# Second expert stage: shift and 1/std applied by VectorE to the down projection's result, W2 centred over its rows, output norm on ScalarE

**Trace summary.** One profiled execution on the slowest core, in us unless ns is written; L12 is line 12 of the kernel. 1 busy time (PEld: TensorE's weight loads), 2 busy tenths in 40 slices (PEclk: granted clock), 3 DMA queues, 4 the chain that ended last, 5 costly groups with the idle time before them and its releaser, 6 DMA issues.

```text
span 735.4 us, 17004 instructions
## 1 busy us (share of the span) xinstructions
PE 677.4 (92%) x4636; PEld 445.6 (61%) x4637; DVE 518.8 (71%) x1896; ACT 444.8 (60%) x1197; POOL 221.2 (30%) x365
## 2 busy tenths in 40 slices
PE   3899999998698999999999699999989999999996
PEld 1677777766455565665656366666665656656563
DVE  6586555558458798778787666666648788787885
ACT  2533343355345757667676687777857676766754
POOL 2617000057053017700000045555557782000000
PEclk9899999999799999999999999999999999999999
DMA  8961111112900001100000011111101100000011
GB/s 263 299 196 53 30 47 43 33 38 63 366 1 1 1 8 53 55 11 0 0 0 0 18 37 44 42 40 39 36 25 49 51 18 0 0 0 0 1 29 30
DMA packets 47566, 37.18 MB, mean 51 GB/s; under 512 B 4833, under 2 KB 41505, under 8 KB 47394
## 3 DMA queue, kind: packets, MB, share of 16 engines
q1 hardware_dynamic: 44450, 30.34, 13.8%
q0 software_dynamic: 3072, 6.30, 2.8%
HBM read 24.30 MB, written 12.32 MB: 50 GB/s over the span
## 4 chain that ended last, share of the span: by engine, by line
PE 66%; DVE 12%; ACT 8%; issue 7%; POOL 3%; DMA 2%; SPq 1%; DVEq 0%; ACTq 0%; POOLq 0%
PE bank L655 9%; PE bank L426 8%; PE bank L330 6%; PE bank L376 6%; PE bank L389 6%; PE bank L648 5%; PE bank L808 4%; PE bank L642 4%; PE bank L349 4%; PE bank L640 4%; PE bank L439 3%; ACT pr L496 3%; DVE prT L404 3%; PE bank L658 2%; POOL xn L1238 2%
## 5 line engine op out<-in xcount | busy, mean ns | idle before, releaser
L496 ACT ACTIVATE pr<-sm,nmax 128x128 f32<-128x128 f32 (+3 forms) x272 | 149.9, 553 | 121.3 <-DVE nmax L551 120.8
L551 DVE CUSTOM_DVE_ANT_0 sm<-bank,maskw 128x128 f32<-128x128 f32 (+3 forms) x272 | 122.5, 487 | 14.5 <-issue 11.6
L389 PE MATMUL bank<-ident,pr 128*128 128x128 f32 x680 | 109.2, 286 | 16.0 <-DVE prT L404 7.1
L389 PEld LDWEIGHTS bank<-ident,pr 128*128 128x128 f32 x680 | 74.4, 142 | 60.9 <-DVE nmax L551 34.1
L562 DVE TENSOR_SCALAR pr<-pr,rinv 128x128 f32<-128x128 f32 (+3 forms) x272 | 101.0, 411 | 5.1
L376 PE MATMUL bank<-kT,qT 64*64 64x128 f32 (+3 forms) x1024 | 100.2, 462 | 0.0
L655 PE MATMUL bank<-wreg,hT 128*128 (+1 forms) x624 | 83.1, 276 | 1.2 <-ACT ys L748 0.6
L655 PEld LDWEIGHTS bank<-wreg,hT 128*128 128x128 f32 x624 | 75.7, 192 | 1.8 <-issue 1.6
L426 PE MATMUL bank<-prT,vv 128*64 128x128 f32 (+3 forms) x512 | 76.0, 439 | 0.0
L648 PEld LDWEIGHTS bank<-ident,sm 128*128 128x128 f32 x312 | 35.2, 140 | 58.7 <-ACT sm L858 38.4
L426 PEld LDWEIGHTS bank<-prT,vv 128*64 128x64 f32 x512 | 35.3, 136 | 51.8 <-issue 47.3
(11 more groups left out here) (192 smaller groups left out, 1185.1 us busy)
## 6 DMA issues: line engine op xcount, KB each, us to landing
xs<-sorted SPq DMA_DIRECT2D x62, 64.0 KB, 1.7
made<-ys SPq DMA_DIRECT2D x62, 64.0 KB, 1.5
sorted<-zeros SPq DMA_DIRECT2D x1, 2560.0 KB, 15.4
wreg<-in_L_ffn_W_dram SPq DMA_DIRECT2D x1, 2048.0 KB, 9.5
wreg<-in_L_ffn_b_dram SPq DMA_DIRECT2D x1, 2048.0 KB, 13.9
wreg<-in_L_ffn_w_gate_dram SPq DMA_DIRECT2D x1, 1792.0 KB, 10.0
wreg<-in_L_ffn_w_up_dram SPq DMA_DIRECT2D x1, 1792.0 KB, 13.7
wreg<-in_L_ffn_w_down_dram SPq DMA_DIRECT2D x7, 256.0 KB, 6.5
```

The lines of the kernel that those rows point to most:

```text
L389: mm = nc.tensor.transpose(bank[4 + g % 2][:, at:at + P], pr[:, par, h, q_off(qt) + kt * P:q_off(qt) + (kt + 1) * P], ident[:, :])
L496: nc.scalar.activation(pr[:, par, h, q_off(qt):q_off(qt) + n], sm[:, qt % 2, h, 0:n], ACT.Exp, bias=nmax[:, par, c:c + 1], scale=-1.0, acc ...
L551: nc.vector.tensor_tensor_reduce(sm[:, qt % 2, h, 0:n], scores_at(qt, h), maskw[:, T - n:T], A.scale, 3e38, ALU.add, ALU.min, nmax[:, par, ...
```

**Old kernel.**

| | us |
|---|---|
| median of 3 runs | 738.19 |
| lowest, highest | 733.89, 739.34 |
| profiled execution, its span | 735.4 |
| TensorE busy | 677.4 (92%) |
| VectorE busy | 518.8 (71%) |
| ScalarE busy | 444.8 (60%) |
| GpSimd busy | 221.2 (30%) |

**Task.**

```python
h = jnp.einsum('td,edf->etf', xt, W1) + b1[:, None, :]      # f = 512
h = _layernorm(jax.nn.relu(h), g1, be1)
y = jnp.einsum('etf,efd->etd', h, W2) + b2[:, None, :]      # d = 128
y = _layernorm(jax.nn.relu(y), g2, be2)
out = jnp.einsum('te,etd->td', gate, y)                     # gate: 0 but for the best two
...
x = x + _L1_attn_ref(xn, ...) + _L1_ffn_ref(xn, ...)
```

**Change tried.** After the change the hidden rows go into the down projection without their normalisation. W2 (already multiplied by g1) is centred by subtracting its mean over the 512 rows, so that the mean of the hidden row drops out. VectorE multiplies the result by 1/std and adds the folded shift in one operation. The output's normalisation moves from two operations of GpSimd to one of ScalarE. The fold gives be1 and g1 products on all partitions, in four rounds through one PSUM bank.

```diff
@@ tiles in SBUF @@
-        shift_row = raw1_all[0:1, 2 * E * D:].rearrange("p (e d) -> p e d", e=E)
+        shift_rep = raw1_all[:, 2 * E * D:].rearrange("p (e d) -> p e d", e=E)
...
-        b2_row = hT[0:1, :, :, :].rearrange("p a c t -> p (a c t)")
+        mean_rep = hT[:, :, :, :].rearrange("p a c t -> p (a c) t")
...
+        yn = prT[:, 0, 0:2 * D].rearrange("p (a d) -> p a d", a=2)
...
-        hrs = sb("hrs", [P, 2, 2])
+        hrs = sb("hrs", [P, 4, 2])
@@ TensorE, expert stage @@
         def pe_hidden(pe, m, j, par):
-            pe.wait_ge(m.h, j + 1)
+            pe.wait_ge(m.h if m is M0 else m.relu, j + 1)
...
-        def pe_down(pe, m, j, par, weights, shift=None):
+        def pe_down(pe, m, j, par, weights):
             pe.wait_ge(m.hte, j + 1)
-            pe.wait_ge(m.ye if m is M0 else m.yr, j)
+            pe.wait_ge(m.ye if m is M0 else m.yz, j)
             for c in range(HC):
-                mm = nc.tensor.matmul(bank[5][:, 0:D], hT[:, par, c, :], weights(c), start=(c == 0),
-                                      stop=(c == HC - 1 and shift is None))
-            if shift is not None:
-                mm = nc.tensor.matmul(bank[5][:, 0:D], ones_f[:, :], shift, start=False, stop=True)
+                mm = nc.tensor.matmul(bank[5][:, 0:D], hT[:, par, c, :], weights(c), start=(c == 0), stop=(c == HC - 1))
             mm.then_inc(m.dn, 1)
@@ moe1_act: the hT copy now comes ahead of the Sqrt @@
                 if ok1(j + 2):
                     act.wait_ge(M1.add, j + 3)
+                    if not isinstance(j, int) or j >= 0:
+                        act.wait_ge(M1.ht, j + 1)
+                        act.wait_ge(M1.stat, j + 1)
                     nc.scalar.activation(hh[:, s, :], sg[:, s, :], ACT.Relu).then_inc(M1.relu, 1)
...
+                if ok1(j - 2):
+                    act.wait_ge(M1.sh, j - 1)
+                    if not isinstance(j, int) or j >= 4:
+                        act.wait_ge(M1.yg, j - 3)
+                    nc.scalar.activation(yn[:, s, :], yb[:, s, :], ACT.Identity, bias=hsh[:, s:s + 1],
+                                         scale=hrs[:, q, 1:2]).then_inc(M1.yn, 1)
                 if ok1(j - 1):
-                    act.wait_ge(M1.dn, j)
-                    if not isinstance(j, int) or j >= 3:
-                        act.wait_ge(M1.yg, j - 2)
-                    nc.scalar.activation(yb[:, 1 - s, :], bank[5][:, 0:D], ACT.Relu).then_inc(M1.yr, 1)
-                if ok1(j + 1):
-                    act.wait_ge(M1.sh, j + 2)
-                    v = hh[:, 1 - s, :]
-                    nc.scalar.activation(v, v, ACT.Identity, bias=hsh[:, s:s + 1], scale=hrs[:, s, 0:1]).then_inc(M1.h, 1)
+                    act.wait_ge(M1.yz, j)
+                    nc.scalar.activation(yb[:, 1 - s, :], yb[:, 1 - s, :], ACT.Relu).then_inc(M1.yr, 1)
@@ moe1_dve @@
                 e = expert_of(dve, j + 2) if ok1(j + 2) else None
+                e_out = expert_of(dve, j - 1) if ok1(j - 1) else None
...
                     dve.wait_ge(M1.sd, j + 2)
-                    nc.vector.reciprocal(hrs[:, s, :], hsd[:, s, :]).then_inc(M1.rst, 1)
+                    if not isinstance(j, int) or j >= 4:
+                        dve.wait_ge(M1.yn, j - 3)
+                    nc.vector.reciprocal(hrs[:, q, :], hsd[:, s, :]).then_inc(M1.rst, 1)
                     dve.wait_ge(M1.rst, j + 2)
-                if h:
-                    nc.vector.scalar_tensor_tensor(hsh[:, s:s + 1], hmv[:, s, 0, 0:1], -1.0, hrs[:, s, 0:1], ALU.mult,
+                if y:
+                    nc.vector.scalar_tensor_tensor(hsh[:, s:s + 1], hmv[:, s, 1, 0:1], -1.0, hrs[:, q, 1:2], ALU.mult,
                                                    ALU.mult).then_inc(M1.sh, 1)
+                if ok1(j - 1):
+                    dve.wait_ge(M1.dn, j)
+                    if not isinstance(j, int) or j >= 3:
+                        dve.wait_ge(M1.yn, j - 2)
+                    nc.vector.scalar_tensor_tensor(yb[:, 1 - s, :], bank[5][:, 0:D], hrs[:, (q + 2) % 4, 0:1],
+                                                   shift_rep[:, bass.ds(e_out, 1), :].rearrange("p a d -> p (a d)"),
+                                                   ALU.mult, ALU.add).then_inc(M1.yz, 1)
@@ moe1_pool @@
-                v = yb[:, s, :]
-                nc.gpsimd.tensor_tensor(v, v, hmv[:, s, 1, 0:1].broadcast_to([P, D]), ALU.subtract).then_inc(M1.ym, 1)
-                pool.wait_ge(M1.ym, j + 1)
-                nc.gpsimd.tensor_tensor(v, v, hrs[:, s, 1:2].broadcast_to([P, D]), ALU.mult).then_inc(M1.yn, 1)
...
-                nc.gpsimd.tensor_tensor(ys[:, s, :], v, g, ALU.mult).then_inc(M1.yg, 1)
+                nc.gpsimd.tensor_tensor(ys[:, s, :], yn[:, s, :], g, ALU.mult).then_inc(M1.yg, 1)
@@ loads: b2 goes to all partitions, behind w1 and b1 @@
-            sp.dma_start(b2_row, b2.rearrange("(a e) d -> a (e d)", a=1)).then_inc(s_w2, 16)
...
-            for dst, src in ((g2_rep, g2), (be2_rep, be2)):
+            for dst, src, done in ((shift_rep, b2, s_b2), (g2_rep, g2, s_g2), (be2_rep, be2, s_g2)):
@@ GpSimd, before the scatter @@
-            pool.wait_ge(s_fold, 3)
+            pool.wait_ge(s_foldc, 1 + FOLDS)
             for k in range(E * HC):
                 v = w2_w[:, k // HC, k % HC, :]
                 ins = nc.gpsimd.tensor_scalar(v, v, g1_col[:, k:k + 1], 1.0, ALU.mult, ALU.mult)
+            ins.then_inc(s_w2g, 1)
+            pool.wait_ge(s_w2g, 1)
+            for e in range(E):
+                v = w2_w[:, e, :, :]
+                ins = nc.gpsimd.tensor_tensor(v, v, mean_rep[:, e, :].unsqueeze(1).broadcast_to([P, HC, D]), ALU.subtract)
             ins.then_inc(s_w2s, 1)
@@ TensorE, between the layers @@
-            def fold(qt):
-
-                if qt == 0:
+            def fold(n):
+
+                col, half = FOLD_OF[n]
+                if n == 0:
                     pe.wait_ge(s_wlow, PAIRS)
-                    pe.wait_ge(s_w2, 32)
-                elif qt == QT // 2:
-                    pe.wait_ge(s_foldc, 2)
-                for e in range(2 * qt, 2 * qt + 2):
-                    o = bank[7][0:1, bass.ts(e % 4, D)]
+                    pe.wait_ge(s_w2, 16)
+                pe.wait_ge(s_foldc, 1 + n)
+                for e in range(4 * half, 4 * half + 4):
                     for c in range(HC):
                         k = e * HC + c
-                        nc.tensor.matmul(o, be1_col[:, k:k + 1], w2_w[:, e, c, :], start=(c == 0), stop=False)
-                    mm = nc.tensor.matmul(o, ones_f[:, 0:1], b2_row[:, bass.ts(e, D)], start=False, stop=True)
-                if qt % 2:
-                    mm.then_inc(s_fold, 1)
+                        v = (be1_col, g1_col)[col][:, k:k + 1].broadcast_to([P, P])
+                        mm = nc.tensor.matmul(bank[7][:, bass.ts(e % 4, D)], v, w2_w[:, e, c, :], start=(c == 0), stop=(c == HC - 1))
+                mm.then_inc(s_fold, 1)
...
-                pe.wait_ge(s_foldc, 3)
+                pe.wait_ge(s_foldc, 1 + FOLDS)
@@ ScalarE and VectorE, between the layers @@
-                if qt % 2:
-                    act.wait_ge(s_fold, 2 + qt // 2)
-                    h = 4 * (qt // 2)
-                    nc.scalar.activation(shift_row[:, h:h + 4, :].rearrange("p e d -> p (e d)"), bank[7][0:1, :],
-                                         ACT.Copy).then_inc(s_foldc, 1)
+                if qt in (1, 2):
+                    act.wait_ge(s_fold, 2 + qt)
+                    h = 4 * FOLD_OF[qt][1]
+                    nc.scalar.activation(mean_rep[:, h:h + 4, :].rearrange("p e d -> p (e d)"), bank[7][:, :],
+                                         ACT.Copy, scale=1.0 / HID).then_inc(s_foldc, 1)
...
+            def shifts(n):
+                h = 4 * FOLD_OF[n][1]
+                v = shift_rep[:, h:h + 4, :].rearrange("p e d -> p (e d)")
+                dve.wait_ge(s_b2, 16)
+                dve.wait_ge(s_fold, 2 + n)
+                V.tensor_tensor(v, bank[7][:, :], v, ALU.add).then_inc(s_foldc, 1)
...
             layer1_stats(3)
+            shifts(0)
             dve_lead(dve, A1, {qt: lambda b=qt + 1: dve_normalise(dve, 1, b) for qt in range(B - 1)})
+            shifts(3)
...
             moe1_dve(dve)
+            dve.wait_ge(M1.yg, TILES1)
...
+FOLD_OF = ((0, 0), (1, 0), (1, 1), (0, 1))
+FOLDS = len(FOLD_OF)
```

More of the change, by code:

```diff
@@ L233, in two_layers @@
         s_g2 = sem("out_scales_loaded")
+        s_w2g = sem("w2_multiplied")
+        s_b2 = sem("b2_loaded")
         s_w2s = sem("w2_scaled")
@@ L307, in __init__ @@
                 self.sd = sem("m1_roots")
+                self.yz = sem("m1_out_shifted")
                 self.yr = sem("m1_out_relu")
-                self.ym = sem("m1_out_centred")
                 self.yn = sem("m1_out_normalised")
@@ L789, in run1, with of @@
         def run1(eng, step, first, stop):
-            j = loops(eng, step, first, ((4, TILES1 - 4, 4, True),))
-            while j < stop:
```

(39 more changed lines are left out.)

**Effect.**

| | before | after |
|---|---|---|
| median, us | 737.29 (4 runs) | 768.93 (4 runs) |
| lowest, highest | 733.89, 739.34 | 767.97, 770.14 |
| profiled execution, its span | 735.4 | 766.7 |
| TensorE busy | 677.4 (92%) | 671.3 (88%) |
| VectorE busy | 518.8 (71%) | 539.6 (70%) |

What follows compares the result with a forecast made beforehand. TensorE was taken as the limit in the second expert stage's steady state. From 738.2 us, less 12 for the stage, plus 7 for the fold and handovers, came 733 us, 8 times in 10 between 723 and 743.

Steps and rivals of the forecast that it cites:

- a gain of 12 us in the expert stage: Second expert stage: taking the shift matmul's two passes off TensorE gains about 12 us, at most 16.4 us.
- a loss of 7 us in the fold ahead of it: Fold of W2, before the stage: 16.5 us in place of 10.6, 6 us more, plus 1 us for handovers and logits.
- VectorE's slack of 0.81 us: Second expert stage: VectorE's idle time per tile covers its added operation (0.28) and the shorter period (0.41), 0.12 us to spare.
- The new operation: VectorE, second expert stage: one more 128x128 operation, estimated at 0.28 us from its statistics over the same shape.
- the forecast 2.85: Second expert stage: expected period near 2.85 us, against 3.14 us from tile to tile before.
- The ring over ScalarE: Second expert stage: VectorE's bias add, four ScalarE operations, output statistics, VectorE; closing no faster than 3.14 us gives 745 us.
- ScalarE's output norm: ScalarE, second expert stage: a 128x128 normalisation of about 0.3 us replaces the hidden row's 0.80 us one.
- The centring of W2 on GpSimd: Ahead of the stage: centring falls where GpSimd idles and should be hidden.

**Why the prediction was wrong.**

The prediction was 733 us, from a gain of 12 us in the expert stage and a loss of 7 us in the fold ahead of it; measured were 768.93 us against 737.29.

**The main cause** is a register load that the prediction had not priced. The shift's row depends on the expert of the tile, so VectorE now loads a second expert index from SBUF in each step, at the step's head, where the engine has nothing queued. One load holds its sequencer for 0.62 us, two for 1.24 us. With the second load left out and expert 0's row taken always, the changed kernel took 741.62 us in place of 768.93, 27.3 of the 31.6 us that were lost; that run also drops the register address of the row, about 0.13 us a tile. With the load only moved behind the issue of a 0.69 us operation, it took 752.14 us. Added to the kernel before (with a tiny copy at the loaded index), it made that kernel 20 us slower, 758.5 us.

**The step that failed: "VectorE's slack of 0.81 us then pays for that and for the shorter period."** The idle 0.81 us a tile was put down to a wait for ScalarE's relu, and the prediction took all of it for free time. But the one load that the kernel before already made, 0.62 us, ran inside that wait; only about 0.2 us of it was slack. About as much again lay in a wait for TensorE, ahead of the bias add (kernel before, 450 to 530 us):

```profile
L891 DVE TENSOR_TENSOR sm<-bank,wreg 128x512 f32<-128x512 f32 x25 | 17.3, 692 | 4.8 <-PE bank L808 3.6
```

The new operation takes 0.35 us (0.28 had been estimated), but it was not what broke the sum: the load that follows runs at the same time, and with the second load left out a step of VectorE took 2.84 us with the operation in it. The second load, 0.62 us, did not fit. VectorE became the limit, and TensorE's shorter work bought nothing: the stage's mean time of a tile rose from 3.05 to 3.45 us.

**The gain came out in size once the load was gone, in part by luck.** Without the second load the stage takes 2.75 us a tile in the mean; 39 tiles x 0.30 us = 11.7 us less than before, where 12 had been forecast. A step took 2.84 us against the forecast 2.85, but VectorE with its remaining load set it, and that load was no term of the forecast. The ring over ScalarE that was named as the danger did not set the period: with the load gone and the ring untouched the time fell by 27 us. ScalarE's output norm was 0.48 us and not 0.3, which cost nothing visible.

**The fold's loss was about as forecast, but two losses beside it were not.** The fold's rounds took TensorE 17.6 us, where 16.5 had been forecast and 10.6 had been counted for the kernel before. The stage began 13.1 us late. With b2 loaded ahead of the other weights, no centring, and the second load moved behind the bias add, it began 5.7 us late, near the 7 us given for the fold; of these 5.7 us, 1.7 were there before the fold's first matmul. "The centring of W2 on GpSimd falls in a stretch where that engine idles and should be hidden" failed. GpSimd was idle there, VectorE was not: while GpSimd subtracted (1.33 us an operation), pairs of VectorE's 128x512 normalisations took 2.69 us in place of 0.88, at the head of the chain. Without the centring the kernel took 764.81 us, 4.1 us less. The Trainium skill's page "SBUF — State Buffer", section "Who interferes with whom", says that VectorE shares one of its two pairs of SBUF ports with GpSimd, that this pair is an exclusive lock which the first to issue holds for the whole instruction, and that `tensor_scalar` is among the VectorE operations that can take it. The trace agrees: 2.69 / 2 = 1.35 us for each normalisation is the length of one GpSimd subtraction. That b2, which the shift now needs on all partitions, had been put behind W1 and b1 in the queue was overlooked: it landed at 200.94 us with VectorE waiting. With b2 moved forward TensorE's wait behind it fell from 6.50 to 2.13 us, and the time by 2.2 us, hardly more than the spread of the runs.

**Still open:** moving the load gave 10 us less than leaving it out. By the traces a step then is 0.35 us longer, from the load's overhang past the add (0.22 us) and the register address (about 0.14 us), but no run changed one of them alone. And b2's early load and the missing centring are worth 11.0 us together but 6.3 us one by one. Most of that difference lies in the fold's first two rounds, which took between 8.4 and 11.4 us in kernels with the same code for them, as the granted clock was higher or lower. Why the clock differs is not known, so a difference of 2 or 3 us ahead of the stage says little about an edit.

**What to carry to other kernels.**

Before an operation is given to an engine, count the register loads and register addresses that it brings. They appear in no busy time; look for the engine's sequencer in the chain of waits, and subtract loads already hidden in a wait before calling it slack. Put a register load behind the issue of a long operation, not at the head of a step. Work given to an idle engine is not hidden where its operations hold up those of a busy one, as GpSimd's subtractions did VectorE's normalisations. And a DMA load whose data are needed earlier than before has to move up its queue.

**What the runs showed of the hardware.**

- A load of one index from SBUF to a register took VectorE's sequencer 0.31 us, with 0.19 us of register arithmetic and gaps 0.62 us in all, and VectorE did nothing meanwhile but finish what had been issued before. The Trainium skill's page "DMA: Bandwidth & Descriptors", section "Latency and other measured facts", puts the floor of a `tensor_load` at about 600 ns; the load's own record here is half that, and the 0.62 us with what surrounds it comes near it.
- How much VectorE suffered differed with GpSimd's operation. Beside the subtractions with two tensor inputs (1.33 us each) its pairs of 128x384 and 128x512 normalisations took three times as long or more. Beside the scaling with one (0.37 us each) a pair of 128x128 took 0.80 us in the changed kernel and 0.61 us in the one without centring, where it takes 0.48 us with GpSimd idle. Whether the inputs or the length of the operation matter was not tested.
- Weight columns read by a broadcast 128 wide cost hardly more per matmul than single columns did. At a granted clock of 1.00 in both, 32 instructions took 3.84 us and eight with a single column 1.03 us; less the 0.27 us of the last one that is (3.84 - 0.27) / 31 = 0.115 us from one to the next against (1.03 - 0.27) / 7 = 0.109 us.
